# Graph-layer biases written into PSUM by ScalarE, and three evictions split by banks

**Profile.** How to read it: one execution, slowest core, us unless ns; L and a number is a source line. 1 busy time by engine, 2 the same in 40 slices (tenths; PEclk the granted TensorE clock), 3 DMA queues, 4 the chain that set the end, 5 groups by cost and what they waited for, 6 DMA issues and landing times.

```text
span 477.7 us, 6831 instructions
## 1 busy us (share of the span) xinstructions
PE 438.2 (92%) x2425; PEld 376.1 (79%) x2425; DVE 363.3 (76%) x708; ACT 297.5 (62%) x477; POOL 93.9 (20%) x218
## 2 busy tenths in 40 slices
PE   2589997996898999999989999999999999999994
PEld 1467874444798998989768888889999998888784
DVE  6888877888585857644999978777778885877665
ACT  1566866908555363646998968676767565655553
POOL 3999500004455546300000000000000000000000
PEclk9999998997799999999999999999999999999999
DMA  8900000000000000000000000000000100002103
GB/s 273 289 2 1 0 0 1 1 0 0 1 0 1 3 1 0 1 1 0 1 1 1 1 0 1 1 1 0 1 2 0 46 22 23 28 16 68 44 23 88
DMA packets 17291, 11.28 MB, mean 24 GB/s; under 512 B 575, under 2 KB 17134, under 8 KB 17262
## 3 DMA queue, kind: packets, MB, share of 16 engines
q1 hardware_dynamic: 17180, 10.88, 7.7%
q10 hardware_dynamic: 82, 0.02, 0.0%
HBM read 6.71 MB, written 4.19 MB: 23 GB/s over the span
## 4 chain that ended last, share of the span: by engine, by line
PE 77%; DVE 11%; ACT 5%; POOL 4%; issue 1%; DMA 1%; DVEq 0%; ACTq 0%; POOLq 0%
PE ps L447 21%; PE ps L448 21%; PE ps L449 21%; PE ps L527 5%; PE ps L616 2%; PE ps L614 2%; PE ps L615 2%; DVE st L1129 1%; PE ps L720 1%; DVE h_lo L1366 1%; DVE lnst L1080 1%; POOL lnt L389 1%; PE ps L550 1%; DVE gate L1346 1%; DVE gate L1459 1%
## 5 line engine op out<-in xcount | busy, mean ns | idle before, releaser
L893 ACT ACTIVATE gate<-ps,lbias 128x512 f32<-128x512 f32 (+2 forms) x248 | 144.7, 657 | 69.5 <-PE ps L449 66.8
L447 PE MATMUL ps<-h_hi,wl_hi 128*128 128x512 f32 (+3 forms) x256 | 94.4, 369 | 1.3 <-DVE h_lo L1366 1.3
L448 PE MATMUL ps<-h_lo,wl_hi 128*128 128x512 f32 (+3 forms) x256 | 93.9, 367 | 0.0
L449 PE MATMUL ps<-h_hi,wl_lo 128*128 128x512 f32 (+3 forms) x256 | 93.7, 366 | 0.0
L447 PEld LDWEIGHTS ps<-h_hi,wl_hi 128*128 128x128 f32 x256 | 48.4, 189 | 9.6 <-DVE h_lo L1366 2.0
L449 PEld LDWEIGHTS ps<-h_hi,wl_lo 128*128 128x128 f32 x256 | 48.4, 189 | 6.9
L1461 DVE TENSOR_TENSOR gate<-gate 128x512 f32<-128x512 f32 (+2 forms) x35 | 21.3, 609 | 42.5 <-ACT gate L893 42.5
L448 PEld LDWEIGHTS ps<-h_lo,wl_hi 128*128 128x128 f32 x256 | 48.3, 189 | 6.2
L447 PE MATMUL ps<-mid_hi,wl_hi 128*128 128x512 f32 (+3 forms) x148 | 53.2, 359 | 0.0
L449 PE MATMUL ps<-mid_hi,wl_lo 128*128 128x512 f32 (+3 forms) x148 | 52.2, 353 | 0.0
L448 PE MATMUL ps<-mid_lo,wl_hi 128*128 128x512 f32 (+3 forms) x148 | 52.1, 352 | 0.0
(11 more groups left out here) (185 smaller groups left out, 954.0 us busy)
## 6 DMA issues: line engine op xcount, KB each, us to landing
out_dram<-x_row SPq DMA_DIRECT2D x16, 256.0 KB, 2.3
x_row<-in_x_dram SPq DMA_DIRECT2D x3, 1024.0 KB, 12.0
x_row<-in_x_dram SPq DMA_DIRECT2D x2, 512.0 KB, 5.2
raw_l<-in_L_gnn_Wih_dram SPq DMA_DIRECT2D x4, 256.0 KB, 5.2
raw_l<-in_L_gnn_Whh_dram SPq DMA_DIRECT2D x3, 256.0 KB, 4.1
raw_a<-in_adj_dram SPq DMA_DIRECT2D x1, 256.0 KB, 2.8
raw<-in_L_gnn_W_dram SPq DMA_DIRECT2D x2, 128.0 KB, 7.0
raw_g<-in_L_gnn_Wg_dram SPq DMA_DIRECT2D x2, 64.0 KB, 5.7
```

Of the source, the lines that this page charges most:

```text
L447: pe.matmul(dst, w_hi, m_hi, start=start, stop=False, skip_group_check=True)
L448: pe.matmul(dst, w_hi, m_lo, start=False, stop=False, skip_group_check=True)
L449: return pe.matmul(dst, w_lo, m_hi, start=False, stop=stop, skip_group_check=True)
L893: act.activation(gate[:, u % SLOTS, f, 0:cols], ps[:, bank_of(u, f), 0:cols], ACT.Tanh if f == 2 else ACT.Sigmoid, bias=lbias[:, col:col + ...
```

**Old kernel.**

- time, median of 3 runs: 478.19 us (476.49 to 478.35)
- time of the profiled execution: 479.67 us
- its span in the profile: 477.7 us
- PE (matmuls) busy: 438.2 us, 92%
- PEld (weight loads) busy: 376.1 us, 79%
- DVE (VectorE) busy: 363.3 us, 76%
- ACT (ScalarE) busy: 297.5 us, 62%
- POOL (GpSimd) busy: 93.9 us, 20%
- chain that ended last, by engine: PE 77%, DVE 11%, ACT 5%, POOL 4%
- mean granted clock of TensorE: 0.982

**Computes.**

```python
h = relu(layernorm(x))
x = x + L0_gnn(h, adj, ...)                 # two products with batch norms
h = relu(layernorm(x))
# L1_gnn:
h = relu(einsum('ts,bsh->bth', adj, h @ Wg0 + bg0))
h = relu(einsum('ts,bsh->bth', adj, h @ Wg1 + bg1))
for p in range(1, 5):                       # windows of p nodes
    last = lstm_last(Wih[p-1], Whh[p-1], bih[p-1], bhh[p-1], windows_of(h, p))
    h = h.at[:, every p-th node, :].set(last)
x = x + h
```

**Change tried.** A tile `bias_rows` holds the bias for each feature and node (row sum times bias, one VectorE instruction per layer). Before a group's first weights and before its second aggregate, ScalarE copies it, repeated for four graphs, into the two banks, and the matmuls add to it (`start` is False there). The 64 bias matmuls go. The first weights now write banks 4+2k and the second weights banks 2k, so that the tile can be written ahead. `write_whole` makes one full-bank matmul for each of the four upper banks ahead of the first seeding. The evictions of aggregate, r and u go bank by bank, on ScalarE and on VectorE, with a semaphore step for each bank; the eviction of h stays whole. In setup, the building of `bg_r` and `rs_rows` goes, with six small loads and two memsets on GpSimd, and two rows join the vector load.

```diff
             def first_weights(i, k):
 
-                pe.wait_ge(agg2_tail, 2 * i + k + 1)
+                pe.wait_ge(seeded_1, 2 * i + k + 1)
                 for c in range(2):
-                    dst = ps[:, 2 * k + c, :]
-                    for n in range(2):
-                        pe.matmul(dst[:, n * N:(n + 1) * N], bg_r[:, 0, :], rs_rows[:, :], start=n == 0, stop=False,
-                                  skip_group_check=True)
+                    pe.wait_ge(agg2_tail, 2 * (2 * i + k) + c + 1)
+                    dst = ps[:, 4 + 2 * k + c, :]
                     cols = slice(c * BANK, (c + 1) * BANK)
-                    last = three(dst, wg_hi[:, 0, :], wg_lo[:, 0, :], s_hi[:, k, cols], s_lo[:, k, cols], False, True)
-                last.then_inc(r_ps, 1)
+                    three(dst, wg_hi[:, 0, :], wg_lo[:, 0, :], s_hi[:, k, cols], s_lo[:, k, cols],
+                          False, True).then_inc(r_ps, 1)
...
             def second_aggregate(i, k):
 
-                pe.wait_ge(u_tail, 2 * i + k + 1)
-                for c in range(2):
-                    for n in range(2):
-                        pe.matmul(ps[:, 4 + 2 * k + c, n * N:(n + 1) * N], bg_r[:, 1, :], rs_rows[:, :],
-                                  start=n == 0, stop=False, skip_group_check=True)
+                pe.wait_ge(seeded_2, 2 * i + k + 1)
                 for b in range(GB):
+                    if b % 2 == 0:
+                        pe.wait_ge(u_tail, 2 * (2 * i + k) + b // 2 + 1)
...
+            def write_whole(k):
+
+                pe.wait_ge(x1_ready, 4 + k)
+                for c in range(2):
+                    last = pe.matmul(ps[:, 4 + 2 * k + c, :], ident_r[:, :], wl_hi[:, 0, :, :].rearrange("p q c -> p (q c)"),
+                                     start=True, stop=True, skip_group_check=True)
+                last.then_inc(whole_bank, 1)
+
+            write_whole(0)
             first_weights(0, 0)
             rows_ahead(0, 0)
             aggregate_rows(0, 1)
+            write_whole(1)
             second_weights(0, 0, True)
...
             def aggregated_head(i, k):
 
                 act.wait_ge(agg2_ps, 2 * i + k + 2)
-                act.activation(s_hi[:, k, :], both(2 * k), ACT.Copy).then_inc(agg2_head, 1)
+                for c in range(2):
+                    act.activation(s_hi[:, k, c * BANK:(c + 1) * BANK], ps[:, 2 * k + c, :], ACT.Copy).then_inc(agg2_head, 1)
...
+            def seed(layer, k, done):
+
+                act.activation(both(4 + 2 * k).rearrange("p (b t) -> p b t", b=GB),
+                               bias_rows[:, layer, :].unsqueeze(1).broadcast_to((P, GB, N)), ACT.Copy).then_inc(done, 1)
+
+            def seed_1(i, k):
+
+                if i == 0:
+                    act.wait_ge(whole_bank, k + 1)
+                else:
+                    act.wait_ge(h_tail, 2 + 2 * (i - 1) + k + 1)
+                seed(0, k, seeded_1)
+
+            def seed_2(i, k):
+
+                act.wait_ge(r_tail, 2 * (2 * i + k + 1))
+                seed(1, k, seeded_2)
...
             def graph_layers(i, more, batch_too, aggregated):
                 if not aggregated:
                     aggregated_head(i, 0)
+                seed_1(i, 0)
                 aggregated_head(i, 1)
+                seed_1(i, 1)
                 for k in range(2):
                     first_weights_head(i, k)
+                seed_2(i, 0)
                 second_weights_head(i, 0)
+                seed_2(i, 1)
                 if batch_too:
                     batchnormed(i + 3, 0)
                 second_weights_head(i, 1)
...
             dve.wait_ge(rs_ps, 1)
-            split(rs_r[:, :], rs_l[:, :], ps[:, 7, 0:N]).then_inc(rs_read, 1)
-            dve.wait_ge(rs_read, 1)
-            dve.tensor_copy(rs_rows[0:1, :], rs_r[0:1, :].bitcast(F32))
-            dve.tensor_copy(rs_rows[32:33, :], rs_l[32:33, :].bitcast(F32))
-            dve.tensor_copy(rs_rows[64:65, :], rs_r[64:65, :].bitcast(F32))
-            dve.wait_ge(ld_bg, 16 * 6)
-            link(split(bg_r[:, :, :], bg_l[:, :, :], raw_bg[:, :, :]))
-            dve.tensor_copy(bg_r[64:65, :, :], bg_l[64:65, :, :].bitcast(F32))
+            for layer in range(2):
+                last = dve.tensor_scalar(bias_rows[:, layer, :], ps[:, 7, 0:N], vec[:, R_BG + layer:R_BG + layer + 1], None,
+                                         ALU.mult)
+            last.then_inc(rs_read, 1)
```

More of the change, by code:

```diff
@@ L43, in gnn_lstm_kernel @@
     R_BHH = R_BIH + SKIP * GATES
-    ROWS = R_BHH + SKIP * GATES
+    R_BG = R_BHH + SKIP * GATES
+    ROWS = R_BG + 2
     ctx = ExitStack()
@@ L73, in gnn_lstm_kernel @@
         ones = at("ones", [P, P], F32, AT_Z2 + 16 * KIB)
-        rs_r = at("rs_r", [P, N], F32R, AT_Z2 + 17 * KIB)
-        rs_l = at("rs_l", [P, N], F32R, AT_Z2 + 18 * KIB)
-        bg_l = at("bg_l", [P, 2, P], F32R, AT_Z2 + 19 * KIB)
         ahat_hi = at("ahat_hi", [P, TT, N], F32R, AT_Z2 + 20 * KIB)
@@ L80, in gnn_lstm_kernel @@
         raw_g = at("raw_g", [P, 2, D], F32, AT_Z2 + 29 * KIB)
-        raw_bg = at("raw_bg", [P, 2, D], F32, AT_Z2 + 30 * KIB)
         raw_v = at("raw_v", [ROWS, D], F32, AT_Z2 + 31 * KIB)
@@ L127, in gnn_lstm_kernel @@
         wg_lo = sb("wg_lo", [P, 2, P], F32R)
-        bg_r = sb("bg_r", [P, 2, P], F32R)
-        rs_rows = sb("rs_rows", [P, N], F32R)
+        bias_rows = sb("bias_rows", [P, 2, N])
         vec = sb("vec", [P, ROWS])
@@ L153, in sem @@
             return ctx.enter_context(nc.semaphore(name))
-        ld_adj, ld_w1, ld_w, ld_vec, ld_bg, ld_lstm = (sem(n) for n in ("ld_adj", "ld_w1", "ld_w", "ld_vec", "ld_bg", "ld_lstm"))
+        ld_adj, ld_w1, ld_w, ld_vec, ld_lstm = (sem(n) for n in ("ld_adj", "ld_w1", "ld_w", "ld_vec", "ld_lstm"))
         LOADS = [(0, GB), (GB, GB)] + [(c * CB, CB) for c in range(1, CHUNKS)]
@@ L163, in gnn_lstm_kernel @@
         rs_read = sem("rs_read")
+        whole_bank = sem("whole_bank")
+        seeded_1, seeded_2 = sem("seeded_1"), sem("seeded_2")
         ident_ready = sem("ident_ready")
@@ L336, in _ @@
                 sp.dma_start(raw_l[:, SKIP + w - 1, :, :], Whh[w].rearrange("(q p) d -> p q d", p=P)).then_inc(ld_lstm, 16)
[L337 to L340, removed]
             for c, t, half in PIECE:
@@ L355, in _ @@
                                base=0, pattern=[[-1, P]], channel_multiplier=1).then_inc(const_ready, 1)
-            pool.memset(raw_bg[:, :, :], 0.0).then_inc(const_ready, 1)
             pool.memset(ones[:, :], 1.0).then_inc(const_ready, 1)
-            pool.memset(rs_rows[:, :].bitcast(F32), 0.0).then_inc(const_ready, 1)
             pool.memset(powers[:, :], -0.5).then_inc(const_ready, 1)
-            pool.wait_ge(const_ready, 6)
+            pool.wait_ge(const_ready, 4)
             links = {"value": 0}
@@ L458, in aggregate @@
                 last.then_inc(done, 1)
-            pe.wait_ge(const_ready, 5)
+            pe.wait_ge(const_ready, 3)
             pe.wait_ge(ld_adj, 16)
@@ L494, in _ @@
                         last.then_inc(z1_ps, 1)
-            pe.wait_ge(ld_vec, 16 * 8)
+            pe.wait_ge(ld_vec, 16 * 10)
             pe.wait_ge(z1_sb, 2 + 2 * NG)
@@ L582, in rows_ahead @@
                 pe.wait_ge(y_ready, 2 * i + 5 + k + 1)
-                pe.wait_ge(h_tail, 2 * i + k + 1)
                 pe.wait_ge(x1_ready, 2 * i + 4 + k)
-                rows_again(k, 4 + 2 * k)
+                pe.wait_ge(agg2_tail, 2 * (2 * i + k + 1))
+                rows_again(k, 2 * k)
             def aggregate_rows(i, k):
@@ L592, in first_weights @@
             def first_weights(i, k):
-                pe.wait_ge(agg2_tail, 2 * i + k + 1)
+                pe.wait_ge(seeded_1, 2 * i + k + 1)
                 for c in range(2):
-                    dst = ps[:, 2 * k + c, :]
-                    for n in range(2):
-                        pe.matmul(dst[:, n * N:(n + 1) * N], bg_r[:, 0, :], rs_rows[:, :], start=n == 0, stop=False,
-                                  skip_group_check=True)
+                    pe.wait_ge(agg2_tail, 2 * (2 * i + k) + c + 1)
+                    dst = ps[:, 4 + 2 * k + c, :]
                     cols = slice(c * BANK, (c + 1) * BANK)
-                    last = three(dst, wg_hi[:, 0, :], wg_lo[:, 0, :], s_hi[:, k, cols], s_lo[:, k, cols], False, True)
-                last.then_inc(r_ps, 1)
+                    three(dst, wg_hi[:, 0, :], wg_lo[:, 0, :], s_hi[:, k, cols], s_lo[:, k, cols],
+                          False, True).then_inc(r_ps, 1)
             def second_weights(i, k, rows_too):
-                pe.wait_ge(r_tail, 2 * i + k + 1)
                 if rows_too:
                     pe.wait_ge(x1_ready, 2 * i + 5 + k + 1)
-                else:
-                    pe.wait_ge(h_tail, 2 * i + k + 1)
                 for n in range(GB * TT):
+                    if n % 4 == 0:
+                        pe.wait_ge(r_tail, 2 * (2 * i + k) + n // 4 + 1)
                     cols = slice(n // TT * N + n % TT, (n // TT + 1) * N, TT)
```

(74 more changed lines are left out.)

**Predicted.** The prediction took TensorE to bound the kernel between about 120 and 220 us. Its terms, -8.5 + 0.8 + 2 - 1.5 - 0.5 = -7.7 us, were shaded to -7: 471.2 us, range 467 to 476 us.

**Outcome.** Faster: a run takes 0.94% less time than it did.

The changed kernel takes 473.08 us (median of 5 runs, 472.72 to 473.82), the kernel before 478.19 us (median of 5, 476.48 to 478.65). The ratio is 0.9906, with a 95% interval from 0.9882 to 0.9930: 5.1 us faster.

The account below looks back on a forecast made before the run.

Parts of the forecast that it names:

- 8.5 us, nearly all on the path: Graph layers, TensorE: removing 64 bias matmuls at 0.13 us each, a little more for early ones, saves 8.5 us.
- The 0.2 us added for early ones at a lower clock: Early bias matmuls on TensorE: a little more than 8.3 us, as the granted clock was 0.63 there; called 8.5 us.
- about 1.5 us: Waits ahead of the first weights: by single banks a tail follows its products sooner, returning about 1.5 us.
- some 0.2 us for each of 24 evictions: ScalarE: each of 24 evictions cut in two adds some 0.2 us of work, most of it hidden.
- some 2 us: Last two chunks, ScalarE: the seeding for k=1 delays r's first tail by 0.8 us, giving back some 2 us.
- "0.8" for the whole-bank products: TensorE: four added whole-bank matmuls of 512 columns, up to 1.5 us, half filling a wait; counted as +0.8 us.
- The setup: "0.5 us": Setup, VectorE: the shorter setup saves perhaps 0.5 us.
- The rival, 487 us: In-order ScalarE becomes the path, losing 1.03 us on each of 16 seedings: about 487 us; chance of slower 0.06.

**Why the prediction was right, and which of its terms were off.**

The forecast was 471.2 us, in a range from 467 to 476; measured were 473.08 us. The direction and its ground hold: in the graph layers TensorE is the engine that is nearly always busy, and the change takes work off it. The gain was put at 7.0 us and is 5.1 us. That it came so near is in part luck: the terms added up to 7.7 us, of which 0.7 were shaved off without a reason given; the matmuls brought 2.9 us less than forecast and the setup 0.5 us less, and the evictions 0.7 us more made up for a part.

The runs compared here were read by stage: "the stage" is the time from the end of the first aggregate to the first product of the recurrent layers, 94.95 us in the kernel before (in its second profile) and 89.88 us after the change. Outside of it the two take the same time.

**The main cause, with its number.** Two parts of nearly equal size add up. With the bias matmuls replaced by the seeding alone (evictions whole) the stage takes 2.55 us less than before, with the evictions by banks alone 2.23 us less, with both 5.07 us less (89.88 against 94.95 us); the times of the three kernels are 475.7, 476.2 and 473.1 us, against 477.9 to 478.2 us. From the kernel before to the changed one, step by step: evictions by banks -2.2 us, bias matmuls gone -5.6 us, seeding and whole-bank products +2.8 us.

**The 64 bias matmuls: "8.5 us, nearly all on the path".** This is the step that failed. Their time on the engine was about right: the forecast had 0.13 us each, and it is 0.118 us by the distance between starts at full clock, 7.6 us. (The 0.2 us added for early ones at a lower clock was read from a stretch that ends at 126 us, and the first of them starts at 126.7.) But with the matmuls left out and nothing in their place the stage fell by 4.9 us, and by 5.6 us with the evictions by banks. They had stood in front of waits and shortened them: without them the wait of the first weights of group 1 for the aggregate's tail grew from 0.52 to 0.99 us in each of the last two chunks, and a wait of 0.61 us for r's tail came up in chunk 1. With the evictions by banks these are gone, but other waits grew: 0.8 us in those for the tail of the next group's normalised rows, and 0.6 us in gaps ahead of and in the first weights of group 1. The row that has TensorE busy for 13.00 of 13.00 us (168 to 181 us) was read as a stage without slack; the next wait, 0.52 us, ended 2 us behind that window, at 183 us.

**The evictions by banks: "about 1.5 us".** Mis-sized, and too small: 2.2 us alone, 2.5 us on top of the seeding. Both waits of 0.52 us went, the one of 2.37 us fell to 1.41, and with each of the two went 0.27 us more, the overlap of neighbouring matmuls that a wait breaks and that the list of waits does not count. The cost was put too high: "some 0.2 us for each of 24 evictions" was 0.06 to 0.07 us where the halves follow each other at once (1.09 against 1.03 us on ScalarE, 1.29 against 1.22 us on VectorE). Over all 24 it was 2.4 us of ScalarE's and 1.9 us of VectorE's busy time (314.1 against 311.7 us and 363.2 against 361.3 us with the evictions whole), 0.10 and 0.08 us each. Little of it can lie on the path: in the last two chunks the cut eviction runs ahead of the seeding that TensorE waits for.

**The seeding: "some 2 us" given back, and "0.8" for the whole-bank products.** The sum of the two, 2.8 us, is what was measured (2.8 us), and that is luck, for its places were others than forecast. It was to delay the tail of r ahead of the second weights; no such wait is in the trace. In fact the first weights of group 1 wait for their own seeding, 0.71 us in each of the last two chunks, since it stands on ScalarE behind the eviction of the aggregate (it ends at 179.60, they start at 179.65). With the two instructions exchanged the waits went, and chunks 2 and 3 took 20.37 and 14.53 us in place of 20.93 and 15.18, which is what they take without any bias at all (20.41 and 14.47 us). In those chunks, then, all of the seeding's price, 1.2 us, was its place in ScalarE's order, and none of it ScalarE's load. The other 1.5 us lie in chunks 0 and 1, by the distances between the same products in the kernel with no bias at all and evictions by banks: 0.7 us from the first aggregate to the first weights, where the first two whole-bank products and the first seeding stand (2.10 against 1.41 us), 0.5 us around the other two whole-bank products (6.21 against 5.74 us), and 0.5 us around a wait of 0.72 us in chunk 1; 0.2 us come back elsewhere. That wait is of the change's new bank layout: `rows_ahead` now writes the transposed rows to banks 2k in place of 4+2k (the diff above leaves that out), and the aggregate in them must first have been read for its tail. It stayed, at 0.74 us, when the seeding was moved.

**The setup: "0.5 us".** Nothing: VectorE works 1.9 us less there, but the last product of the first half of the network ends at 106.74 us in both kernels.

**The rival, 487 us,** had ScalarE become the path, with 1.03 us lost on each of 16 seedings. The seedings are there and as long as that, but only three of the 16 are waited for, and ScalarE stays at 67% busy.

**The clock.** The first profile of before and that after the change differ by 6.5 us, the medians by 5.1. In the profile of the kernel before, the granted clock was 0.57 from 126 to 130 us; in a second profile of the same kernel it was 1.00 there, and the stage was 0.83 us shorter. That part of the difference is no gain of the change. The Trainium skill, "TensorE: Matmul & The Clock Gate", section "What's actually happening", says that the throttled state is the default, that activity lifts it, and that where the switch falls varies from run to run; by it, equal waits could end at either clock. The traces agree: behind the same wait of 2.37 us it was 0.57 in one profile of the kernel before and 1.00 in the other; and behind waits of 1.72 and 1.74 us it was 0.50 in the kernel with the seeding moved ahead and 1.00 in the changed kernel.

**Open:** some 0.6 us of the bias matmuls' 7.6 us that are in none of the waits above; what parts the runs of one kernel into clusters 1.5 us apart; and what the first seeding, with its wait of 1.63 us in chunk 0, would cost if the bank were written earlier, which was not tried (it stands behind the aggregate's eviction on ScalarE, too).

**What to carry to other kernels.**

Work taken from an engine that is busy all the time is worth its time less the waits that it stood in front of: look at the next wait behind every instruction you remove, and cut the chain that ends it in the same change. Here 7.6 us of matmuls paid 4.9 us alone, and 7.8 us together with evictions by banks, which alone paid 2.2 us. When a helper engine takes the work over, its place in that engine's program order can matter more than its length, as in the last two chunks here: put it ahead of the instruction whose result it will be used with, if its own inputs are there.

**What the runs showed of the hardware that was not expected.**

- Two half-size evictions back to back cost 0.06 to 0.07 us more than one whole: 1.09 us against 1.03 us on ScalarE, 1.29 us against 1.22 us on VectorE. Alone, a half takes 0.60 and 0.69 us, so two that stand apart cost more, 1.20 us on ScalarE.
- ScalarE writes a 128x1024 float32 tile into PSUM, from 256 columns in SBUF read four times over, in 1.02 to 1.04 us, as long as it takes to evict one, and matmuls add to it. Why the change first makes a full-bank matmul is stated by the Trainium skill, "PSUM — Partial Sum Buffer", section "The four PSUM rules": writes of ScalarE do not touch the bits that decide between adding and overwriting, and only matmuls set them. No run here shows what happens without it.
- Behind a wait of 1.7 us or more the granted clock can come out at either level: in one and the same kernel it was 0.57 or 1.00 behind a wait of 2.37 us, and in two kernels that differ by the order of two ScalarE instructions 24 products took 3.14 or 4.63 us at the same place of the program. A kernel that differs from another by 1 us has to be compared stage by stage, with the clock of each stage beside it.
